# Cross attentions with whole query weights and one block each, with changed fills in the self attentions

### Which function is being tuned?

```python
# block 0
h = _layernorm(x, ln1_g, ln1_b)
x = _attention(h, h, sa_wq, sa_wk, sa_wv, sa_wo, sa_bo) + x
h = _layernorm(x, ln2_g, ln2_b)
x = _attention(h, cond_emb, ca_wq, ca_wk, ca_wv, ca_wo, ca_bo) + x
h = _layernorm(x, ln3_g, ln3_b)
p = h @ ff_w1 + ff_b1
...
# the cross attention of block 1
h = _layernorm(x, ln2_w, ln2_b)
q = (h @ q_w + q_b).reshape(B, T, H, HD).transpose(0, 2, 1, 3)
k = (enc @ k_w + k_b).reshape(B, S, H, HD).transpose(0, 2, 1, 3)
v = (enc @ v_w + v_b).reshape(B, S, H, HD).transpose(0, 2, 1, 3)
attn = jnp.einsum('bhtd,bhsd->bhts', q, k) * scale
attn = jnp.where(enc_mask[:, None, None, :], neg, attn)
attn = jax.nn.softmax(attn, axis=-1)
ca = jnp.einsum('bhts,bhsd->bhtd', attn, v).transpose(0, 2, 1, 3).reshape(B, T, C)
x = x + ca @ out_w + out_b
```

### Which lines change?

Both cross attentions are rewritten. The query weights of all heads (and the thin biases) are fetched with the key and value weights during the projection before; `wq_next`, its copies, and the reload of one pair's values (`v_cur`) are gone. Keys and values are made in the same block as the units, in three PSUM banks that the units use later, with the first query and first score between them. The run-time loop is written out. In a slot TensorE before did the query projection three units ahead, scores two ahead, the turn of the present unit and the values of the unit before; now the order is score, next query, values, turn, with the lags in the diff; the thin one turns a unit two slots after its score.

In the thin self attention, query and key projections come in four pieces of 256 columns, the maxima are in another order, six instead of five are made ahead, and `load_top` is issued by GpSimd. In the wide self attention the two clears of `k_stage` move from VectorE to GpSimd, and the wait for them from the start of TensorE and of the transfers to their first users.

```diff
-    maxima = [("m", r, f) for r in range(PAIRS) for f in range(len(top))]
+    maxima = [("m", r, f) for r, f in (
+        (0, 1), (0, 0), (0, 4), (0, 5), (0, 6), (0, 7),
+        (0, 2), (0, 3), (0, 8), (0, 9), (1, 0), (1, 2), (1, 1), (1, 4), (1, 5), (1, 6), (1, 7), (1, 8), (1, 3), (1, 9))]
+    assert len(set(maxima)) == PAIRS * len(top)
     LAST_M = maxima[-1]
-
+    NPROJ = 4
+    PW = T // NPROJ
+
+    EARLY = 6
     lanes = {s: [] for s in range(NB)}
-    early, count = 5, [2, 2, 2, 2, 3, 2, 2]
-    at = early
-    for s, n in enumerate(count):
-        lanes[s] += [(1, m) for m in maxima[at:at + n]]
-        at += n
-    lanes[0].append((2, ("p", 0)))
-    lanes[2].append((2, ("p", 1)))
-    lanes[7] += [(2, maxima[0]), (1, ("t",))]
-    lanes[8] += [(2, maxima[1]), (2, maxima[2])]
-    lanes[9] += [(2, maxima[3]), (2, maxima[4])]
-    assert at == len(maxima) and early == 5
-
-    prologue = [(0, ("p", 0)), (0, ("p", 1)), (1, ("p", 0)), (1, ("p", 1))] + [(0, ("v", n)) for n in range(4)]
+    for n, m in enumerate(maxima[EARLY:]):
+        lanes[n // 2].append((1, m))
+    for n in range(NPROJ):
+        lanes[n].append((2, ("p", n)))
+    lanes[7] += [(2, maxima[0]), (1, ("t",)), (2, maxima[1])]
+    lanes[8] += [(2, maxima[2]), (2, maxima[3])]
+    lanes[9] += [(2, maxima[4]), (2, maxima[5])]
...
+                pool.wait_ge(cleared, 1)
+                load_top(0)
+                pool.wait_ge(cleared, B)
+                load_top(1)
...
+                        if s == LOWER + 1 and i + 2 < NI:
+                            load_top(i + 2)
...
+                    if is_first(g, b) and h == 0:
+                        sp.wait_ge(cleared, 1)
...
-                sp.wait_ge(cleared, 2)
...
+                    if is_first(g, b) and s == 0:
+                        pe.wait_ge(cleared, 2)
...
-                pe.wait_ge(cleared, 2)
...
-                kb = k_stage[:].bitcast(F32)
-                dve.memset(kb[MROW:P, :, :, 1, :], 0.0).then_inc(made, 1)
-                dve.wait_ge(made, 1)
-                dve.memset(kb[MROW:MROW + 2, :, :, 1, :], 1.0).then_inc(cleared, 1)
...
+                kb = k_stage[:].bitcast(F32)
                 pool.memset(q_stage[:].bitcast(F32)[MROW:P, :, :, 1, :], 0.0).then_inc(cleared, 1)
+                pool.memset(kb[MROW:P, :, :, 1, :], 0.0).then_inc(made, 1)
+                pool.wait_ge(made, 1)
+                pool.memset(kb[MROW:MROW + 2, :, :, 1, :], 1.0).then_inc(cleared, 1)
...
+    NS = 4
+    KVB = 3
+    O_LAG, T_LAG, D_LAG, C_LAG = (2, 1, 1, 3) if wide else (3, 2, 2, 4)
...
+        kv_bank = [t_ps[:, 0, :], t_ps[:, 1, :], o_ps[:]]
...
-                if wide:
-                    load_q(0)
-                    load_v(0)
-                    with nc.allow_non_contiguous_dma("small vectors"):
-                        fetch_early(sp, prefetch)
-                    sp.wait_ge(wq_set, 1)
-                    load_q(1)
-                    with sp.Fori(1, ROUNDS - 1, 1) as g:
-                        sp.wait_ge(wq_set, g + 1)
-                        load_q(g + 1)
-                        sp.wait_ge(o_full, g * SR)
-                        load_v(g)
-                    sp.wait_ge(o_full, (ROUNDS - 1) * SR)
-                    load_v(ROUNDS - 1)
...
+                pe.wait_ge(w_in, DMA * w_count)
+                keys_of(0)
+                query(0)
+                keys_of(1)
+                score(0)
+                for g in range(2, QG):
+                    keys_of(g)
+                for i in range(NV):
+                    values_of(i)
+
...
+                    if n:
+                        score(n)
+                    query(n + 1)
+                    weighted(n - O_LAG)
+                    turn(n - T_LAG)
+
+                slots(slot)
 
...
+                    if wide:
+                        evict(n - 2)
+                        query(n + 1)
+                        exponent(n)
+                    else:
+                        exponent(n - 1)
+                        query(n + 1)
+                        evict(n - 2)
+
...
-                    a = ahead(n, 4)
-                    if wide and at(a)[1] == 0 and exists(a):
-                        wait(dve, q_full, a, 0)
-                        dve.wait_ge(wq_in, (at(a)[0] + 1) * DMA)
-                        dve.tensor_copy(wq[:], wq_next[:]).then_inc(wq_set, 1)
...
+                    if wide:
+                        invert(n - 1)
+                        copy(n - C_LAG)
+                        if n:
+                            take(n)
+                    else:
+                        copy(n - C_LAG)
+                        if n:
+                            take(n)
+                        invert(n - 1)
+
...
+                    scale(n - D_LAG)
+                    shift(n)
...
-                with scoped("wk0", [P, KC, HEADS * 64]) as wk, scoped("wv0", [P, KC, HEADS * 64]) as wv:
-                    kv = {"wk": wk, "wv": wv, "sem": kv_in[0]}
-                    fetch_kv = [(wk[0:CW], by_rows(L0["ca_wk"], CW), kv_in[0]), (wv[0:CW], by_rows(L0["ca_wv"], CW), kv_in[0])]
+                with scoped("wk0", [P, KC, HEADS * 64]) as wk, scoped("wv0", [P, KC, HEADS * 64]) as wv, \
+                        scoped("wq0", [P, KD, HEADS * 64]) as wq:
+                    fetch_kv = [(wk[0:CW], by_rows(L0["ca_wk"], CW), kv_in[0]), (wv[0:CW], by_rows(L0["ca_wv"], CW), kv_in[0]),
+                                (wq[:], by_rows(L0["ca_wq"]), kv_in[0])]
+                    kv = {"wk": wk, "wv": wv, "wq": wq, "sem": kv_in[0], "count": len(fetch_kv)}
```

More of the change, by code:

```diff
@@ L121, in thin_attention @@
             prologue.append((0, ("v", 4 + n // 5)))
-    prologue += [(0, ("t",))] + [(1, m) for m in maxima[:early]]
+    prologue += [(0, ("t",))] + [(1, m) for m in maxima[:EARLY]]
     def width(item):
@@ L531, in _, with load_top @@
             def _(pool):
+                def load_top(i):
+                    b = i % B
+                    pool.wait_ge(drained, filled(i, ("p", NPROJ - 1)))
+                    for j in range(G):
+                        r, base = head(j)
+                        for dst, at in ((k_top, G * dh + dh * j), (q_top, dh * j)):
+                            pool.dma_start(dst[base:base + dh, b, r, :].bitcast(F32),
+                                         hi[at:at + dh, b, :].bitcast(F32)).then_inc(top_in[b], DMA)
                 def take_sums(i):
@@ L1142, in cross_attention @@
     VW = 64 if wide else 32
-    ROUNDS, SR = (PAIRS, CH) if wide else (CH, PAIRS)
+    UNITS = PAIRS * CH
     PQ = 1 if wide else HR // 2
@@ L1147, in cross_attention, with pair, batch, group @@
     SCALE = float(dh) ** -0.5
[L1148 to L1157, removed]
-    def chunk(n):
[L1160 to L1185, removed]
-        if wide:
[L1187 to L1198, removed]
+    DA = HEADS * dh
+    VC = min(DA, HALF)
+    NV = B * DA // VC
+    NS = 4
+    KVB = 3
+    O_LAG, T_LAG, D_LAG, C_LAG = (2, 1, 1, 3) if wide else (3, 2, 2, 4)
+    def pair(n):
+        return n // CH if wide else n % PAIRS
+    def chunk(n):
+        return n % CH if wide else n // PAIRS
+    def batch(n):
+        return chunk(n) * HALF // T
+    def group(n):
+        return pair(n) * 2 // HR
+    def v_needed(n):
+        return pair(n) * 2 * dh // VC * B + batch(n) + 1
     with ExitStack() as ctx:
@@ L1297, in cross_attention @@
[L1297 to L1300 removed]
+        k_sb = sb("k_sb", [P, 2, B, TC])
+        own = sb("own", [P, HR])
         q_sb = sb("q_sb", [P, 2, HALF])
[L1302 removed]
+        s_sb = sb("s_sb", [P, NS, U, TC])
         top = sb("top", [P, 2, U])
@@ L1341, in per_unit, with slots, unit @@
             return ap.rearrange("p (h u) -> p h u", h=2).unsqueeze(3).to_broadcast((P, 2, TQ, TC))
+        def slots(step):
+            for n in range(UNITS + C_LAG):
+                step(n)
+        def unit(n):
+            return 0 <= n < UNITS
         with nc.Block() as block:
@@ L1430, in _, with bank_free, keys_of @@
-                run(pe, slot)
+                def bank_free(m):
+                    m -= KVB
+                    if 0 <= m < QG:
+                        pe.wait_ge(k_out, m + 1)
+                    elif m >= QG:
+                        pe.wait_ge(v_set, m - QG + 1)
+                def keys_of(g):
+                    bank_free(g)
+                    for k in range(KC):
+                        mm = pe.matmul(kv_bank[g % KVB][:, 0:B * TC].rearrange("p (b t) -> p b t", b=B),
+                                       wk[0:CW, k, g * P:(g + 1) * P], ctxT[0:CW, :, k, 0:TC],
+                                       start=(k == 0), stop=(k == KC - 1))
+                    mm.then_inc(k_full, 1)
@@ new lines, in values_of, with query @@
+                def values_of(i):
+                    b, c = i % B, i // B
+                    bank_free(QG + i)
+                    for k in range(KC):
+                        mm = pe.matmul(kv_bank[(QG + i) % KVB][0:TC, 0:VC], ctxT[0:CW, b, k, 0:TC],
```

(199 more changed lines are left out.)

316 lines of the change are left out of this document (43 added, 273 removed).

### Where does the old version spend its time?

One profiled execution on the slowest core, in us unless ns is written; L12 is line 12 of the kernel. 1 busy time (PEld: TensorE's weight loads), 2 busy tenths in 40 slices (PEclk: granted clock), 3 DMA queues, 4 the chain that ended last, 5 costly groups with the idle time before them and its releaser, 6 DMA issues. The chain is left out here.

```text
span 2126.9 us, 27904 instructions
## 1 busy us (share of the span) xinstructions
PE 1896.6 (89%) x8908; PEld 1086.2 (51%) x8908; DVE 1158.6 (54%) x2189; ACT 781.0 (37%) x1284; POOL 842.2 (40%) x701
## 2 busy tenths in 40 slices
PE   3999999999999999978889989986888885788799
PEld 1444444444444444466545678864433334455578
DVE  5666666666666666533555443336677743577601
ACT  2344444444444444412333232130555561344340
POOL 0366666666666666720222200110234354355100
PEclk9999999999999999988999999996889888899999
DMA  1332323232323232031000011013233320000001
GB/s 50 89 70 62 69 61 68 60 68 60 68 60 68 60 68 62 14 92 30 8 15 7 3 33 25 6 33 55 52 73 64 74 42 16 13 1 1 28 15 40
DMA packets 67847, 94.94 MB, mean 45 GB/s; under 512 B 21232, under 2 KB 50444, under 8 KB 67759
## 3 DMA queue, kind: packets, MB, share of 16 engines
q1 hardware_dynamic: 65455, 91.45, 19.1%
q0 software_dynamic: 2304, 2.36, 0.4%
HBM read 22.84 MB, written 2.24 MB: 12 GB/s over the span
## 5 line engine op out<-in xcount | busy, mean ns | idle before, releaser
L1122 POOL TENSOR_TENSOR x<-x,sa_p_buf 128x1024 f32<-128x1024 f32 x192 | 455.5, 2372 | 165.4 <-ACT sa_p_buf L969 157.5
L969 ACT ACTIVATE sa_p_buf<-sa_score 128x512 f32<-128x512 f32 x512 | 277.7, 595 | 303.1 <-PE sa_score L895 302.9
L1037 DVE TENSOR_REDUCE sa_mx<-sa_front 128x1 f32<-128x512 f32 x512 | 319.7, 682 | 98.8 <-PE sa_front L871 98.8
L895 PE MATMUL sa_score<-sa_q_stage,sa_k_stage 128*128 128x512 f32 x1024 | 323.7, 438 | 0.5 <-DMA sa_q_stage<-x 0.5
L909 PE MATMUL sa_out<-sa_p_buf,sa_v_buf 128*64 128x512 f32 x1024 | 275.7, 617 | 0.0
L895 PEld LDWEIGHTS sa_score<-sa_q_stage,sa_k_stage 128*128 128x128 f32 x1024 | 177.7, 189 | 103.5 <-issue 71.0
L424 ACT ACTIVATE sa_p_buf<-sa_score 128x1024 f32<-128x1024 f32 (+1 forms) x160 | 141.2, 937 | 128.2 <-PE sa_score L360 128.0
L491 DVE TENSOR_REDUCE sa_mx<-sa_front 128x1 f32<-128x512 f32 (+1 forms) x256 | 156.1, 652 | 34.6 <-PE sa_front L334 30.1
L1632 POOL TENSOR_TENSOR x<-x,bias_out 128x1024 f32<-128x1024 f32 x24 | 55.6, 2352 | 268.4 <-SPq L1607 155.4
L1122 POOL TENSOR_TENSOR x<-sa_p_buf 128x1024 f32<-128x1024 f32 x32 | 77.8, 2433 | 170.0 <-ACT sa_p_buf L969 170.0
L1530 POOL TENSOR_TENSOR ca_probs<-ca_s_sb,ca_inv 128x616 f32<-128x616 f32 x64 | 78.0, 1219 | 151.5 <-DVE ca_inv L1488 151.5
(11 more groups left out here) (168 smaller groups left out, 2886.4 us busy)
## 6 DMA issues: line engine op xcount, KB each, us to landing
sa_k_stage<-sa_k_hi SPq DMA_DIRECT2D x64, 256.0 KB, 4.3
sa_q_stage<-sa_q_hi SPq DMA_DIRECT2D x64, 256.0 KB, 5.1
sa_k_stage<-sa_k_lo SPq DMA_DIRECT2D x32, 256.0 KB, 4.8
sa_q_stage<-x SPq DMA_DIRECT2D x32, 256.0 KB, 5.0
x<-in_x SPq DMA_DIRECT2D x8, 512.0 KB, 7.5
sa_q_stack<-sa_hi SPq DMA_DIRECT2D x64, 64.0 KB, 2.3
sa_k_stack<-sa_hi SPq DMA_DIRECT2D x64, 64.0 KB, 2.4
ff_w<-in_L_xattn_ff_w SPq DMA_DIRECT2D x16, 128.0 KB, 2.1
```

The source lines that it names most:

```text
L895: mm = pe.matmul(score_ps[n % NSCORE][:], k_stage[:, b, j, part, kt * P:(kt + 1) * P], q_stage[:, b, j, part, h * HALF:(h + 1) * HALF], st ...
L969: nc.scalar.activation(p_buf[:, s % NPB, j, :], score_ps[n % NSCORE][:], ACT.Exp, scale=SCALE).then_inc(exp_done, 1)
L1037: dve.tensor_reduce(mx[:, b, j, qt, half:half + 1], front_ps[bank(item, j)][:], AX.X, ALU.max).then_inc(drained, 1)
L1122: nc.gpsimd.tensor_tensor(acc[:, h], prev, cur, ALU.add).then_inc(added, 1)
```

### How long did it take before?

| what | value |
|---|---|
| time, median of 3 runs | 2142.35 us (2115.74 to 2152.23) |
| profiled execution, its own time | 2128.59 us |
| its span | 2126.9 us |
| mean granted TensorE clock | 0.945 of full speed |
| TensorE busy | 1896.6 us (89%) |
| VectorE busy | 1158.6 us (54%) |
| ScalarE busy | 781.0 us (37%) |
| GpSimd busy | 842.2 us (40%) |

### Faster or slower?

New time over old: 0.9628, so faster.

The changed kernel takes 2047.68 us, median of 4 runs (2044.08 to 2051.32), beside 2132.32 us for the kernel before, 4 runs (2115.74 to 2152.23). The ratio is 0.9628, with a 95% interval from 0.9546 to 0.9711. On the 2142.35 us that the prediction started from this ratio makes 2062.7 us.

A forecast was written before the change was run, and what follows sets the result against it. The prediction took TensorE to bound the cross attentions, where most of the change acts. Its gains of 30 + 17 + 6 + 4 = 57 us off 2142 gave about 2085 us, between 2052 and 2115.

The forecast's parts named there:

- TensorE bounds the cross attentions, and its idle and half-speed stretches can be won: Both cross attentions, where most of the change acts: TensorE is the bound, so its idle time and half-speed stretches can be won.
- Seven refills of the query weights cost 29 us: Wide cross attention: each refill costs TensorE about 4.2 us in wait and slow projection, 29 us in all, which goes.
- The wide cross attention becomes 14 + 155 + 12 = 181 us: Wide cross attention: 14 us keys and values, 155 for 32 units, 12 fill and drain; a gain of 30 us.
- The thin cross attention gains 20 us less 3 for a longer drain: Thin cross attention: GpSimd waits (16 us) and the 3.61 us weight wait go, together 20 us, less 3 for drain.
- The wide self attention gains 6 us: Wide self attention: the 9.95 us wait for the clears shrinks to that for the weights, 6 us gained.
- The thin self attention gains 4 us from balanced maxima: Thin self attention: better balanced maxima gain 4 us, with GpSimd's extra issues in slots where it has little to do.
- GpSimd has slots with little to do for the issues: Thin self attention: GpSimd's extra issues fall in slots where it has little to do; part of the 4 us term.
- The way to the other side: Thin self attention masking and denominators delayed, VectorE the bound through longer lags: gain eaten, about 2150 us; no separate chance given.

### Why the prediction had the right side and was a third too small

The prediction was 57 us off 2142, about 2085 us, in a range from 2052 to 2115. The traces lie 83.8 us apart, and the medians 84.6 (2132.32 and 2047.68 us); the median is 4 us below the range, while the ratio 0.9628 on the base of the prediction makes 2062.7 us, inside it. The main cause of the outcome is the two cross attentions: alone, with both self attentions left as before, they take the kernel from 2133.05 to 2063.44 us (ratio 0.9699), and in the trace they shed 37.2 and 23.8 us, 61 of the 84. Within them the largest single cause is the refill of the wide query weights from one staging tile: with the weights loaded whole and the rounds written out, and nothing else changed, the wide cross attention fell from 211.5 to 177.2 us and the kernel from 2133.05 to 2095.92 us.

- **TensorE bounds the cross attentions, and its idle and half-speed stretches can be won: right.** A wide unit cost 4.85 us before and 4.80 after; the work stayed and the stops went. In the thin one TensorE was busy 43.77 of 50 us before and 48.62 after.
- **Seven refills of the query weights cost 29 us: right mechanism, a little small.** Measured 34.3 us. The sum had seven refills at 4.2 us; the first fill, which stalled TensorE 3.54 us at the start of the units, belonged to it too, and with the slow matmuls behind it was 5.5 us.
- **The wide cross attention becomes 14 + 155 + 12 = 181 us: mis-sized by 7.** It is 174.3. Keys and values with the first query and the first score between them took 16.3 us (972.1 to 988.4), 31 slots of 4.80 us took 149, and the drain 9. The filling of the pipeline happens behind the key and value matmuls and is not a term of its own.
- **The thin cross attention gains 20 us less 3 for a longer drain: mis-sized by 7.** It gained 23.8. The time from its first matmul to its first score fell from 13.6 to 4.9 us, which is the wait for the weights, the gap between two blocks, and the values now made behind the first score. The rest is the unit, 4.19 to 3.63 us. With the new order in a slot, two slots between score and turn are needed: with one, the stage took 251.9 us, since maxima, sum, scaling, turn and next score then form a ring of 7.7 us a unit. The longer lag did not make the drain longer in time: from the last score to the projection it is 13.2 us, and was 12.8. No run tried the longer lag with the old order, so the gain within the unit is not split between the two.
- **The wide self attention gains 6 us, since its wait of 9.95 us for the clears shrinks to that for the weights: right.** The first projection began 6.3 us earlier (43.91 to 37.64). The 9.7 us between the two traces hold a piece of luck besides: the second projection of the keys ran at half speed in the trace of before, 3.78 us, and at 1.98 us in the changed kernel. The old code, with the same long stop, did this projection in 1.98 us in three of five other kernels and was then at the end of its stage 2.4 to 2.8 us sooner. So the stop does not explain these 3 us, and the gain lies between 6.9 and 9.7 us.
- **The thin self attention gains 4 us from balanced maxima: this step failed.** It gained 14.9, and not by the balance alone. The new order of the maxima with projections in four pieces, but SyncE still issuing the transfers of the top rows, gave the kernel a ratio of 1.0021; GpSimd issuing them, with the old order, 1.0032; and both together 0.9923, from 2133.05 to 2116.35 us. With the new order the last piece of a projection is ready a slot later. On SyncE's queue, which issues 36 transfers of some 0.6 us for each group, that wait held back the stack rows and the maxima. Five times in the stage TensorE then stopped before its scores, 7.2 us in all (the profile names the late transfer for two of the five), and after three of them it ran at half speed for a while (196 matmuls in 34 us, where an undisturbed stretch has 256 in 33). With the old order no transfer was late, and TensorE kept its waits on maxima (29.6 us before, 27.4 with GpSimd issuing), so a free queue brought nothing. Only together the stretch behind the first score went from 272.9 to 246.8 us with this stage changed alone, and to 242.6 in the changed kernel, with the clock from 0.87 to 0.91 and 0.95. The prediction counted waits in microseconds and left out what half speed adds to them.
- **GpSimd has slots with little to do for the issues: right in the loop, wrong at the start.** In the loop TensorE waited 6.3 us for GpSimd's masked probabilities before and 5.5 after. Ahead of the first score its issues stand before the clear of `v_buf`; moved to GpSimd, they add 9 to 10 us there (63.9 to 74.0 us with the old order, 69.8 to 79.2 with the new). The prediction had no term for this stretch, which grew by 15 us in all.
- **The way to the other side, GpSimd's issues that delay the masking and longer lags that leave VectorE the bound, did not happen.** TensorE was busy 48.62 of 50 us in the thin cross attention and VectorE 43.95.

What the whole-stage sums do not split further is the 3 us that the wide cross attention gained beyond the refills; no run separated its new order from its single block. Why TensorE's clock fell after some stops and not after others stays open too.

### What carries over to other kernels?

A staging buffer that must be emptied before it can be refilled costs its wait and also the slow matmuls behind it (2.48 us of wait made 4.23 us of a round here); if the weights fit whole, load them whole in the stage before, and count refills with both parts, the first fill included. When an order within a slot is changed, follow the ring score, take, sum, scale, turn, next score across all engines: the lag has to be long enough that no unit stands in it with its successor. Two changes that each do nothing can gain together, when one moves the readiness of data past a transfer queue's order and the other frees that queue, so try them as a pair before dropping either.

### What did the runs show that was not expected?

- Half speed can cost more than the stop before it. With SyncE issuing the top rows in the new order of the thin self attention, a wait of 1.62 us was followed by a window of 34 us at a granted clock of 0.75 with 196 matmuls, where windows of 31 to 33 us at 1.00 held 243 to 256. But a stop is neither enough nor needed: waits of 1.02 and 1.12 us in the same trace left the clock full, and with this stage changed alone a window of 31 us ran at 0.64 with 188 matmuls and no wait above 0.6 us ahead of it. The Trainium skill, page "TensorE: Matmul & The Clock Gate", section "Part 1: The HAM clock gate", has the half rate as the state from which activity releases the engine; the traces agree at the refills, with a projection of 3.54 us behind a 2.48 us wait where it otherwise takes 1.98.
- The spread of the kernel before goes with this clock. Its fastest run in one set of 19, 2116.82 us, had a mean granted clock of 0.952, and its slowest, 2145.76 us, 0.933. The same code of the thin self attention behind its first score took 272.9, 271.6 and 281.6 us in three kernels that leave it untouched, at 0.87, 0.87 and 0.82. The changed kernel spreads over 7.2 us in four runs, where the kernel before spreads over 36.5.
- An issue of a transfer took 0.48 us on GpSimd and 0.59 us on SyncE for the same rows. The Trainium skill, page "DMA: Bandwidth & Descriptors", section "Rules for kernel authors", says that spreading transfers over issuing engines only saves the time of the sequencer. With the old order of the maxima the runs agree, with a ratio of 1.0032; with the new order the time of SyncE's queue was what counted, and GpSimd as the issuer took the kernel from 2137.11 to 2116.35 us.
